# Moving the cast to float16 of the normalised attention input from GpSimd to VectorE, inside the query stage

## The edit

VectorE casts the high half inside the query stage, in the place of GpSimd. `attn_high` goes from GpSimd's program; VectorE's `attn_input`, so far used for the first image alone, is called in every half-step of the query stage from u = 3 on, between the statistics of the convolution's result and `high`. It keeps the wait on `f_full`. In GpSimd's loop the remaining subtraction now stands ahead of `conv_low` where it stood behind it.

```diff
@@ GpSimd
-            def attn_high(c, u, h):
-
-                pool.wait_ge(f_full, (c - 1) * 2 * PAIRS + PAIRS + 2 * (u + 1))
-                carry(pool)
-                pool.wait_ge(xn_rdy, c * 2 * NU + HALVES * u + h + 1)
-                carry(pool)
-                hi = XHL[:, 0, h, u * UNIT:(u + 1) * UNIT].rearrange("p (y m x) -> p y m x", y=4, m=4)
-                g_.tensor_copy(hi, U[:, u % 2, h].rearrange("p m y x -> p y m x")).then_inc(h_rdy, 1)
-
             def attn_input(c, u, h):
                 pool.wait_ge(h_rdy, c * 2 * NU + HALVES * u + h + 1)
                 carry(pool)
@@ GpSimd, batch
                         if u:
                             add_depthwise(b, u - 1, p)
+                        if s1 and u >= 3:
+                            attn_input(b + 1, u - 3, p)
                         if s2 and p == 1 and u + 1 < GROUPS:
                             conv_low(b + 2, u + 1)
-                        if s1 and u >= 3:
-                            attn_high(b + 1, u - 3, p)
-                            attn_input(b + 1, u - 3, p)
                 if s1:
                     pool.wait_ge(attn_full, (b + 1) * NT + AT_CR)
                     carry(pool)
                     ones()
                     for u in (NU + 1, NU + 2):
                         for p in range(2):
-                            attn_high(b + 1, u - 3, p)
                             attn_input(b + 1, u - 3, p)
@@ VectorE
-            def attn_input(c, u, h):
+            def attn_input(c, u, h, first):
+                if not first:
+                    dve.wait_ge(f_full, (c - 1) * 2 * PAIRS + PAIRS + 2 * (u + 1))
                 dve.wait_ge(xn_rdy, c * 2 * NU + HALVES * u + h + 1)
@@ VectorE, step_q
                 if conv and 0 <= k < 2 * GROUPS:
                     result_stats(b + 2, k)
+                if nxt:
+                    attn_input(b + 1, u - 3, p, False)
                 if conv and p == 1 and u + 1 < GROUPS:
                     high(b + 2, u + 1)
@@ VectorE, first image
-                                attn_input(0, u, h)
+                                attn_input(0, u, h, True)
```

## The program it belongs to

```python
# layer 0: a grouped 3x3 convolution whose kernels are rotated per image, times a per-channel gate
x = x + _L0_conv_ref(_gn(x), base_kernel, ap_w1, ..., meta_b2)
# layer 1: focused linear attention over the 4096 pixels, 8 heads of 32 channels
x = x + _L1_conv_ref(_gn(x), Wq, bq, Wkv, bkv, Wproj, bproj, dwc_w, dwc_b, scale_param)

# inside _L1_conv_ref, with xt the normalised pixels (N x C)
q = xt @ Wq.T + bq
kv = xt @ Wkv.T + bkv
...
q = q / jnp.linalg.norm(q, axis=-1, keepdims=True) * q_norm     # after q ** 3; k likewise
...
z = 1.0 / (jnp.einsum('bic,bc->bi', q, k.sum(axis=1)) + 1e-06)
kv_state = jnp.einsum('bjc,bjd->bcd', k, v)
out = jnp.einsum('bic,bcd->bid', q, kv_state) * z[..., None]
...
out = (out + fm) @ Wproj.T + bproj                               # fm: 5x5 depthwise convolution of v
```

## The kernel as it stood

| | before |
|---|---|
| time, median of 3 runs | 3860.47 us (3857.35 to 3864.0) |
| profiled execution | 3860.47 us, span 3858.7 us |
| TensorE matmul busy | 3519.6 us (91%) |
| VectorE busy | 2830.2 us (73%) |
| ScalarE busy | 2707.2 us (70%) |
| GpSimd busy | 1561.8 us (40%) |
| granted TensorE clock, mean | 0.98 |

### Profiler output for the unedited kernel

One profiled execution on the slowest core, in us unless ns is written; L12 is line 12 of the kernel. 1 busy time (PEld: TensorE's weight loads), 2 busy tenths in 40 slices (PEclk: granted clock), 3 DMA queues, 4 the chain that ended last, 5 costly groups with the idle time before them and its releaser, 6 DMA issues.

```text
span 3858.7 us, 96461 instructions
## 1 busy us (share of the span) xinstructions
PE 3519.6 (91%) x27988; PEld 2854.0 (74%) x27988; DVE 2830.2 (73%) x7995; ACT 2707.2 (70%) x7352; POOL 1561.8 (40%) x1557
## 2 busy tenths in 40 slices
PE   1679999999999999999999999999999999999898
PEld 1248787777877778787777878777787777878787
DVE  7777876767787776877777687676778778675756
ACT  2357676777777677776867767677777767677775
POOL 5551443615345262543526244361534526250402
PEclk9889999999999999999999999999999999999999
DMA  6652634536353452634436263453635344260302
GB/s 217 212 181 73 187 118 131 150 105 184 106 168 111 139 174 85 188 115 142 143 112 199 72 187 115 137 151 105 184 106 168 111 140 150 79 187 24 105 17 77
DMA packets 560058, 516.59 MB, mean 134 GB/s; under 512 B 97600, under 2 KB 491968, under 8 KB 559552
## 3 DMA queue, kind: packets, MB, share of 16 engines
q1 hardware_dynamic: 555200, 508.99, 43.8%
q10 hardware_dynamic: 4352, 1.57, 0.2%
HBM read 351.06 MB, written 134.22 MB: 126 GB/s over the span
## 4 chain that ended last, share of the span: by engine, by line
PE 65%; DVE 9%; ACT 8%; issue 8%; DMA 5%; POOL 2%; SPq 2%; DVEq 0%; ACTq 0%; POOLq 0%
PE F L1551 13%; PE SM L1537 11%; PE VAB L1551 8%; PE F L1590 6%; PE T L1562 5%; PE VAB L1590 5%; PE PP L1641 5%; PE VAB L1620 4%; DMA PL<-xp 4%; PE F L1553 2%; PE T L1611 2%; PE T L1629 2%; ACT K L1324 2%; ACT K L1318 1%; PE VAB L1553 1%
## 5 line engine op out<-in xcount | busy, mean ns | idle before, releaser
L1551 PE MATMUL F<-WQ,XHL 128*128 128x256 f16 x6144 | 821.0, 275 | 27.3 <-ACT V L1358 19.0
L636 POOL TENSOR_TENSOR SL<-PL,SL 128x1122 f16<-128x1122 f32 x112 | 259.9, 2321 | 1098.5 <-DVE SL L970 1098.5
L661 POOL TENSOR_TENSOR XR<-XR,V 128x512 f32<-128x512 f32 x256 | 326.0, 1274 | 895.5 <-DVE XR L1067 895.5
L1551 PEld LDWEIGHTS F<-WQ,XHL 128*128 128x128 f16 (+1 forms) x6144 | 602.8, 99 | 105.3 <-issue 33.6
L1324 ACT ACTIVATE K<-K,SCAL 128x256 f32<-128x256 f32 x1024 | 513.7, 510 | 186.8 <-DVE K L1002 186.7
L1537 PE MATMUL SM<-SL,BD 128*128 128x512 f16 x2688 | 634.9, 385 | 0.0
L1318 ACT ACTIVATE K<-F,SCAL 128x256 f32<-128x256 f32 x1024 | 476.2, 471 | 203.6 <-DVE F L996 190.3
L1002 DVE TENSOR_TENSOR K<-K,F 128x512 f32<-128x512 f32 x512 | 350.6, 685 | 236.3 <-ACT K L1318 146.0
L1537 PEld LDWEIGHTS SM<-SL,BD 128*128 128x128 f16 x2688 | 260.9, 97 | 284.2
L996 DVE TENSOR_TENSOR F<-F,FL 128x512 f32<-128x512 f32 x512 | 353.6, 691 | 156.5 <-PE F L1553 152.2
L1641 PE MATMUL PP<-XR,WP 128*128 128x256 f16 x3072 | 380.7, 274 | 47.3 <-DVE XR L1085 47.3
(11 more groups left out here) (202 smaller groups left out, 6929.5 us busy)
## 6 DMA issues: line engine op xcount, KB each, us to landing
XR<-xr SPq DMA_DIRECT2D x132, 512.0 KB, 5.3
U<-x SPq DMA_DIRECT2D x256, 256.0 KB, 3.3
XR<-x SPq DMA_DIRECT2D x256, 256.0 KB, 4.1
out<-XR SPq DMA_DIRECT2D x256, 256.0 KB, 3.8
PL<-xp SPq DMA_DIRECT2D x112, 561.0 KB, 3.9
RX<-xr SPq DMA_DIRECT2D x118, 512.0 KB, 3.8
x<-RX SPq DMA_DIRECT2D x448, 128.0 KB, 2.7
BD<-RX SPq DMA_DIRECT2D x240, 96.0 KB, 2.2
```

The costliest lines, as they stand in the source:

```text
L661: g_.tensor_tensor(o, o, fm, ALU.add).then_inc(o_rdy, 2)
L1551: t_.matmul(o, XHL[:, xa, h, at], WQ[:, wa, h, c0:c0 + C], start=(k == 0), stop=False)
```

## Expected

TensorE was taken to bound the body, a VectorE-ScalarE loop the hand-over. The hand-over's 0.9 to 1.1 us over 15 images gave 13.5 to 16 us, trimmed to +12 us: 3872 us, range 3856 to 3889 us.

## On the chip

New time over old: 1.0102, so slower.

| | before | changed |
|---|---|---|
| time, median | 3860.47 us (5 runs, 3856.56 to 3872.27) | 3900.43 us (5 runs, 3889.96 to 3905.04) |
| ratio | | 1.0102, 95% interval 1.0081 to 1.0124 |
| profiled execution | 3860.47 us, span 3858.7 us | 3882.95 us, span 3881.2 us |
| GpSimd busy | 1561.8 us | 1428.7 us |
| VectorE busy | 2830.2 us | 2966.4 us |

The changed kernel is 1.0% slower. Its profiled execution is the shortest of the eight on record: it shows 22.5 us of the 40 us.

What follows compares the result with a forecast made beforehand.

Steps and rivals of the forecast that it cites:

- In the body VectorE stays under TensorE, so nothing there: Query stage body: two casts add 1.1 us to VectorE's 11.88 of 15 us, under TensorE's 15.00, so no cost.
- The hand-over, 0.9 to 1.1 us an image: End of query stage: casts in two half-steps each add 0.45 to 0.54 us to the VectorE-ScalarE chain.
- VectorE runs there without a gap: Hand-over, two half-steps: VectorE has no idle time up to the floor ScalarE waits for, so each cast delays it.
- The casts behind these two, four and not three: End of the hand-over: the last three casts fall into VectorE's idle time and cost nothing.
- 15 images: Whole run: 15 images prepare a next one, each paying 0.9 to 1.1 us, 13.5 to 16 us in all.
- GpSimd's side as worth little: Query stage: freeing GpSimd of 240 casts of 612 ns gains little, as it mostly waits for VectorE.
- The one reading of a wait there: TensorE's 0.67 us wait naming GpSimd, at 2108.10, looks like the loop's entry; its tile is wanted many steps later.
- its other side: GpSimd's casts hold TensorE at loop entry and slow VectorE; removal gives about 3851 us; chance of faster 0.12.

## Afterwards

### Why the direction was right and the size wrong

The prediction was 3872 us, 12 us more than before, with 3889 us as its upper end; measured were 3900.43 us, 40 us more. The steps that failed are the body of the query stage, put at nothing, the one stage without a convolution, put at a fifteenth, and two terms that were left out, the new order on GpSimd and the clock. The main cause of the loss is where the cast stands in VectorE's program: ahead of the low half and the floor, in the loop of VectorE, ScalarE and TensorE, and beside GpSimd's addition and subtraction, which hold VectorE's casts up. With the same cast on VectorE but at the end of the half-step, inside the wait for ScalarE's squares, the kernel took 3858.04 us, ratio 0.9994 (0.9985 to 1.0004). With it between the low half and the floor, still in the loop but behind GpSimd's addition, it took 3859.00 us, ratio 1.0007 (0.9995 to 1.0018). So neither VectorE's additional work nor a place in the loop as such makes most of the loss; it goes with the place right behind the quotients, beside GpSimd's operations. That they hold the cast is read from its length, 0.95 us beside the addition and 0.42 us apart from it. No run took GpSimd's addition away and left the cast where it was.

**"In the body VectorE stays under TensorE, so nothing there": wrong.** The body is the time from the first to the last attention matmul of an image. The prediction compared busy shares over 15 us (11.88 + 1.1 against 15). The bound must be read from the half-step. VectorE's long half-step, with a plane to cast, was already filled up to its own loop: 7.71 us with the new order. Only the short one had room. VectorE's cubes (L1002) in the kernel with the new order of GpSimd's loop alone, the cast still on GpSimd, 7.71 and 6.86 us apart:

```profile
2043.66 0.68 DVE L1002 TENSOR_TENSOR K<-K,F 128x512 f32<-128x512 f32 x1
...
2051.37 0.69 DVE L1002 TENSOR_TENSOR K<-K,F 128x512 f32<-128x512 f32 x1 [0.34 <-ACT K L1318]
...
2058.23 0.68 DVE L1002 TENSOR_TENSOR K<-K,F 128x512 f32<-128x512 f32 x1
```

The changed kernel's timeline of VectorE, one long and one short half-step, cube (L993) to cube, and a row of GpSimd's:

```profile
2053.32 0.69 DVE L993 TENSOR_TENSOR K<-K,F 128x512 f32<-128x512 f32 x1 [0.61 <-ACT K L1311]
...
2056.35 0.56 DVE L981 CAST XHL<-U 128x512 f16<-128x512 f32 x1
2056.86 0.24 DVE L952 MEMSET PL<- 64x34 f32 x2
...
2057.82 1.02 DVE L959 CAST SL<-PL 128x1122 f16<-128x1122 f32 x1
2058.77 0.15 DVE L998 RECIPROCAL RATIO<-S 128x2 f32<-128x2 f32 x1
...
2061.81 0.69 DVE L993 TENSOR_TENSOR K<-K,F 128x512 f32<-128x512 f32 x1 [0.61 <-ACT K L1311]
...
2064.84 0.56 DVE L981 CAST XHL<-U 128x512 f16<-128x512 f32 x1
2065.31 0.15 DVE L998 RECIPROCAL RATIO<-S 128x2 f32<-128x2 f32 x1
...
2057.09 1.16 POOL L643 TENSOR_TENSOR XHL<-U,XHL 128x512 f16<-128x512 f32 x1 [0.46 <-DVE XHL L981]
```

The long half-step holds 0.51 us of moved cast (to the next start), and its plane cast takes 1.02 us where it took 0.75: GpSimd's subtraction for the next image (2057.09 to 2058.25) now runs beside it. 7.71 + 0.51 + 0.27 = 8.49 us, the measured one. The short half-step needs 6.55 us with its cast, so 6.55 - 0.47 = 6.08 without, against the 6.85 us that TensorE gave it: 0.77 us of room. The additions, 0.51 + 0.27 + 0.47 = 1.25 us a pair, pass that room by 0.48 us, and the pair went from 14.56 to 15.04 us. With the cast moved behind the low half it took 0.34 us a half-step, no plane cast was stretched, and 2 x 0.34 = 0.68 us fitted into the room: the pair was 14.56 us again. By this sum the body lost time only through the 1.25 - 0.68 = 0.57 us that GpSimd's operations added. Against the kernel with the new order alone it is 1.27 us an image, 16.5 us in 13 images.

**The hand-over, 0.9 to 1.1 us an image: right in place and nearly in size.** It is the time from there to the next image's first matmul. The prediction had two casts in the chain, 0.45 to 0.54 us each. Measured are 15.83 against 14.63 us (14.45 with the new order alone). With the casts of the last three units back on GpSimd it was 14.64 us and the kernel took 3864.13 us, where the kernel before took 3853.51. The last two half-steps grew by 0.49 and 0.81 us: in the last one the cast is held by GpSimd's addition and takes 1.03 us. That VectorE runs there without a gap is not quite so: it waited 0.18 us for ScalarE ahead of the low half (2095.01 in the kernel before). The casts behind these two, four and not three, cost nothing, as forecast.

**"15 images" as 15 equal terms: wrong.** One image's query stage has no convolution beside it, so TensorE is not its bound and each of its half-steps belongs to the loop. It went from 194.6 to 206.0 us, 0.79 us for each half-step with a cast, where the sum had about 1 us for the whole stage. With the casts of that stage alone back on GpSimd the kernel took 3886.96 us. The stage before it (image 13, counted from 0) lost 6.6 us, again more than 1.

**GpSimd's side as worth little: wrong, and with both signs.** The one reading of a wait there held: TensorE's 0.67 us for GpSimd at the entry of the loop is 0.72 us in the changed kernel, with no cast left on GpSimd. But the prediction passed over the new order of GpSimd's loop. Alone, with the cast left on GpSimd, it brought the kernel to 3851.34 us, ratio 0.9979 (0.9970 to 0.9989). The waits fit this: an earlier low half lets SyncE issue the plane's transfer earlier, and ScalarE's wait for it fell from 118.5 us in all to 0.9. The cast on VectorE without that order took 3933.77 us, where the kernel before took 3853.51. The change so hid part of its own cost: its cast costs about 1.2% against the better order. That 3851 us is also the time that the prediction gave for its other side is chance, as it comes by another way. What the prediction gave as the way to the other side, GpSimd's casts slowing VectorE, is turned round: GpSimd's addition and subtraction slow VectorE's casts once there is one more of them.

**The clock was not in the sum.** The changed kernel's runs, eight with the profiled ones, go from 3883 us at a mean granted clock of 0.981 to 3908 us at 0.975, their mean is 0.978; 25 runs of the kernel before have 0.980. Worked out from these, 0.0024 x 3890 = about 9 us of the 40 are the lower clock, an estimate. A kernel that has the same steps in images 0 to 12 (the last image's casts alone back on GpSimd) took 16.5 us more for them in an execution at 0.977 than the changed kernel did at 0.981, so the clock can cost that much. What lowers it is not shown. In the changed kernel's profiled execution the low level (1.2 of 2.4 GHz) stands for 37.5 us within the last 18 us of images 0 to 14, where it stood for 10.2 us before; but over the whole execution it stands for 149 us against 153 before and 156 with the new order alone. There it has moved from the stages ahead of the body into the hand-over and has not grown. Nor do the means follow the length of the hand-over: 0.980 with 15.28 us (the cast behind the low half), 0.980 with 14.45 us (the new order alone).

**The sum.** Against the new order alone the profiled executions show 16.5 us in the bodies, 13 x 1.38 = 17.9 us in the hand-overs, 5.6 us in image 13 and 12.1 us in image 14 (the stage without a convolution), 52 us in all. The spans differ by 29.6 us only, since the key and value and the depthwise stages of images 0 to 12 were 19.2 us shorter in the changed kernel's execution, with less time at the low level, and the start and the last image 3.4 us. The medians lie 49 us apart.

**What the Trainium skill says to this.** The page "SBUF — State Buffer", section "SBUF: two separate sides", says that VectorE, in a mode that uses both ports, and GpSimd take one port pair as an exclusive lock for a whole instruction, whichever starts first, and that the other blocks fully. The trace agrees: the cast that started 0.59 us into GpSimd's addition ended 0.27 us after it and took 0.95 us, against 0.42 us apart from it. The page "VectorE: DVE Perf Modes", section "Mode 2×_2P — use both read ports for one tensor", counts a one-source copy between tiles in SBUF among the operations of such a mode; here the cast of 512 float32 elements takes 408 ns at best; the floor, which has two inputs and works in PSUM, takes 690 ns for as many.

### What to carry to other kernels

Work moved to another engine costs what its place in that engine's program makes it cost: here the same 240 casts cost 1% ahead of the low half, beside GpSimd's operations, and nothing that could be measured against the kernel before either behind the low half or at the end of the half-step, in the engine's wait for its partner. The place has to be chosen by two things: what waits behind it, and what the neighbour engine does at that moment. Room is to be read half-step by half-step, and stage by stage, from start to start of one recurring instruction, since one half-step can be full while the mean over 15 us shows 20% free. A reordering that comes along with such a move deserves a run of its own, here both alone and undone. The profiled execution can be a lucky one: here it showed 22.5 of 40 us, so the other executions' times and granted clocks belong to the account. And a queue that issues transfers in order can turn it into gain or loss on an engine that the diff doesn't touch.

### What the runs showed of the hardware that was not expected

- A VectorE cast between SBUF tiles that starts inside a GpSimd operation is held until about that operation's end: 0.95 us against 0.42 us for 128 x 512, and mostly 1.02 us against 0.75 us for 128 x 1122 in the changed kernel. VectorE operations of the same steps that read PSUM kept their length beside it (the output's `scalar_tensor_tensor` 0.74 us in both kernels).
- It goes the other way too: with the new order alone, GpSimd's subtraction took 1.74 us instead of 1.16 in about 50 of its 256 instances, where VectorE's plane cast ran at the same time. Timelines of VectorE and GpSimd in the kernel with the new order alone:

```profile
2047.66 0.75 DVE L970 CAST SL<-PL 128x1122 f16<-128x1122 f32 x1
...
2047.69 1.74 POOL L652 TENSOR_TENSOR XHL<-U,XHL 128x512 f16<-128x512 f32 x1 [0.18 <-POOL XHL L645]
```
